# Sorting network of a graph kernel: write each stage into a second buffer instead of in place, write the last stage as interleaved pairs, and scale the edge values before they are transposed

### What is the reference?

```python
h = jnp.maximum(_layernorm(x, axis=-1), 0.0)          # x: 12500 x 64
row, col = src, dst                                    # 400000 edges, sorted by dst
for t in range(2):
    m_input = jnp.concatenate([h[col], h[row], edge_weight1], axis=1)
    messages = m_input @ msg_W[t].T + msg_b[t]
    agg = jax.ops.segment_sum(messages, row, num_segments=12500)
    h = _gru_cell(agg, h, gru_Wih[t], gru_bih[t], gru_Whh[t], gru_bhh[t])
return x + h
```

### What does the change do?

- Each stage of the network reads one room (a buffer of both planes) and writes the minima and maxima into another. ScalarE no longer copies minima back; it carries the places that a stage doesn't compare into the new room. The waits are by stage and plane.
- The last stage of the merge writes the regrouped order itself, and the last stages of all write the interleaved pairs, so the four copies that did this are gone.
- ScalarE's side jobs are dealt out anew, one kind (at times two) behind each wide step; HIGH and LOW are done in halves.
- attr is multiplied by its unit on VectorE, which takes one more operation per group, and then transposed; before, a matmul with a scaled identity did both.
- In the preparation the folding of the weights now comes ahead of the words.

```diff
-                dve.wait_ge(attrs_in, 80)
-                nc.vector.tensor_scalar(units[:, 1:2], units[:, 1:2], 2.0 ** -27, None, ALU.mult).then_inc(unit_ready, 1)
...
                 dve.wait_ge(gate_w, 3 * ROUNDS)
...
+                dve.wait_ge(attrs_in, 80)
...
+                step(nc.vector.tensor_scalar(units[:, 1:2], units[:, 1:2], 2.0 ** -27, None, ALU.mult))
+                nc.vector.tensor_scalar(units[:, 0:1], units[:, 1:2], 2048.0, None, ALU.mult)
+                step(nc.vector.tensor_scalar(scratch, attr_in, units[:, 2:3], 2.0 ** 27, ALU.mult, ALU.mult))
...
+        here = [planes[:, v, 0:SORTED] for v in range(2)]
+        there = [dst_i[:].bitcast(F32), attr_room[:, 0:SORTED]]
+        final = planes[:].rearrange("p v n -> p (v n)")[:, 0:2 * SORTED].rearrange("p (n v) -> p n v", v=2)
...
-        def packed(t, blocks, run):
-            return t[:, 0:blocks * run].rearrange("p (b x) -> p b x", b=blocks)
-
-        by_residue = late[:].rearrange("p v (b a) -> p v b a", b=4)
-
-        def in_residues(v):
-
-            return planes[:, v, 0:SORTED].rearrange("p (a b) -> p b a", b=4)
-
...
+                return t[:, at:at + run].rearrange("p (o x) -> p o x", o=1)
+            return t.rearrange("p (c x) -> p c x", x=run)[:, at // run:at // run + 2 * blocks - 1:2, :]
+
+        def to_residues(t, at, blocks, run):
+
+            return t.rearrange("p (b a) -> p a b", b=4)[:, at // 4:at // 4 + 2 * blocks - 1:2, :]
+
+        def in_residues(t, rows, at, run):
+            return t.rearrange("p (b a) -> p b a", b=4)[:, rows, at:at + run]
+
+        def in_pairs_at(v, rows, at, run):
+            return final[:, :, v].rearrange("p (a b) -> p b a", b=4)[:, rows, at:at + run]
...
+        def left_in_order(stage):
+
+            free = [True] * SORTED
+            for place, reach, blocks, run in stage:
+                for at in (place, place + reach):
+                    for b in range(blocks):
+                        free[at + 2 * run * b:at + 2 * run * b + run] = [False] * run
...
+        def stages():
+
+
+            n, now, other = 0, here, there
+            for k, stage in enumerate(STAGES):
+                last = k == len(STAGES) - 1
+                to, other = (late_rooms, other) if last else (other, now)
+                put = to_residues if last else in_order
+                ops = []
                 for place, reach, blocks, run in stage:
-                    yield n, before, blocks, run, [runs(planes, v, at, blocks, run) for v in range(2) for at in (place, place + reach)]
+                    ops.append((n, blocks * run, [[f(t[v], at, blocks, run) for f, t in ((in_order, now), (put, to)) for at in (place, place + reach)]
+                                                  for v in range(2)]))
                     n += 1
+                yield ops, [[(in_order(now[v], *left), put(to[v], *left)) for left in left_in_order(stage)] for v in range(2)]
+                now = to
+            other = here
+            for k, stage in enumerate(LAST_STAGES):
+                last = k == len(LAST_STAGES) - 1
+                to, other = other, now
+
+                def put(v, *where):
+                    return in_pairs_at(v, *where) if last else in_residues(to[v], *where)
+
+                ops = []
                 for low, high, shift, run in stage:
-                    blocks = len(range(4)[low])
-                    yield n, before, blocks, run, [by_residue[:, v, rows, at:at + run] for v in range(2)
-                                                   for rows, at in ((low, 0), (high, shift))]
+                    at = [(low, 0, run), (high, shift, run)]
+                    ops.append((n, len(range(4)[low]) * run, [[in_residues(now[v], *where) for where in at] + [put(v, *where) for where in at]
+                                                              for v in range(2)]))
                     n += 1
+                yield ops, [[(in_residues(now[v], *left), put(v, *left)) for left in left_in_residues(stage)] for v in range(2)]
+                now = to
...
+        PER_JOB = 13
         SUMS = 4
-        SQUARES = SUMS - (-NT // 12)
-        ROOT = SQUARES - (-NT // 12)
-        HIGH = ROOT + 1 - (-NT // 8)
-        LOW = HIGH + 2
-        assert len(WIDE) - ROOT - 2 >= NB - EARLY and WIDE[LOW] < FIRST_STEPS
-
-        def some(job, at, to, n):
-            return range(min(job * n + at, NT), min(job * n + to, NT))
+        MEAN = SUMS - (-NT // PER_JOB)
+        SQUARES = MEAN + 2
+        VAR = SQUARES - (-NT // PER_JOB)
+        ROOT = VAR + 2
+        NORMS = ROOT + 3
+        HIGH = NORMS - (-NT // 8)
+        LOW = HIGH + 4
+        BUSY = [*range(SUMS, MEAN), *range(SQUARES, VAR), HIGH, HIGH + 1, LOW, LOW + 1]
+        COUNTING = [job for job in range(MEAN, len(WIDE)) if job not in BUSY][:NB - EARLY]
+        assert len(COUNTING) == NB - EARLY and WIDE[LOW + 1] < FIRST_STEPS - 1
+
+        def some(job, n):
+            return range(min(job * n, NT), min(job * n + n, NT))
 
...
+                def job_of(job):
+
+                    half = slice(0, NT // 2) if job in (HIGH, LOW) else slice(NT // 2, NT)
                     if job < SUMS:
                         stray_job(job)
...
+                        nc.scalar.activation(parts[:, half, 0:H], h[:, half, 0:H], ACT.Copy).then_inc(sums_done, 1)
...
+                    if job in COUNTING:
...
-                        nc.scalar.activation(by_residue[:, 1], in_residues(1), ACT.Copy).then_inc(regrouped, 1)
-                        act.wait_ge(regrouped, 2)
-                    act.wait_ge(lows_ready[0], n + 1)
-                    act.wait_ge(highs_ready[0], n + 1)
-                    nc.scalar.activation(low_a, packed(lows[0][n % 2], blocks, run), ACT.Copy).then_inc(lows_back[0], 1)
-                    act.wait_ge(lows_ready[1], n + 1)
-                    act.wait_ge(highs_ready[1], n + 1)
-                    nc.scalar.activation(low_b, packed(lows[1][n % 2], blocks, run), ACT.Copy).then_inc(lows_back[1], 1)
...
+                        count_below(EARLY + COUNTING.index(job))
+                    if NORMS <= job < HIGH:
+                        normed(some(job - NORMS, 8))
+
+                steps_done, moves_done = 0, [0, 0]
+                act.wait_ge(words_ready, 3)
+                act.wait_ge(pads_ready, 2)
+                for ops, moves in stages():
+                    if ops[0][0] == FIRST_STEPS - 1:
+                        act.wait_ge(stray_ready, 4)
+                        act.wait_ge(low_ready, 2)
+                    if ops[0][0] == LAST_STEP:
+                        for v in range(2):
+                            act.wait_ge(passed[v], 2 * steps_done)
+                            act.wait_ge(carried[v], moves_done[v])
+                    for v in range(2):
+                        wait(act, passed[v], 2 * steps_done)
+                        wait(act, carried[v], moves_done[v])
+                        for source, target in moves[v]:
+                            nc.scalar.activation(target, source, ACT.Copy).then_inc(carried[v], 1)
+                        moves_done[v] += len(moves[v])
+                    steps_done += len(ops)
+                    for n, _, _ in ops:
+                        if n in WIDE:
+                            job_of(WIDE.index(n))
 
             @block.vector
             def _(dve):
...
-                    wait(dve, lows_back[0], max(before, n - 1))
-                    wait(dve, highs_ready[0], before)
-                    nc.vector.tensor_tensor(packed(lows[0][n % 2], blocks, run), low_a, high_a, ALU.min).then_inc(lows_ready[0], 1)
-                    wait(dve, lows_back[1], max(before, n - 1))
-                    wait(dve, highs_ready[1], before)
-                    nc.vector.tensor_tensor(packed(lows[1][n % 2], blocks, run), low_b, high_b, ALU.min).then_inc(lows_ready[1], 1)
-                    dve.wait_ge(lows_ready[0], n + 1)
-                    nc.vector.tensor_tensor(high_a, low_a, high_a, ALU.max).then_inc(highs_ready[0], 1)
-                    dve.wait_ge(lows_ready[1], n + 1)
-                    nc.vector.tensor_tensor(high_b, low_b, high_b, ALU.max).then_inc(highs_ready[1], 1)
...
+                        for v, (low, high, low_to, high_to) in enumerate(places):
+                            wait(dve, carried[v], moves_done[v])
+                            wait(dve, passed[v], 2 * steps_done)
+                            nc.vector.tensor_tensor(low_to, low, high, ALU.min).then_inc(passed[v], 1)
+                            nc.vector.tensor_tensor(high_to, low, high, ALU.max).then_inc(passed[v], 1)
...
-                sp.wait_ge(paired, 2)
                 sp.dma_start(sorted_dram[FRONT:FRONT + C * SORTED, :].rearrange("(w t) v -> w t v", w=C), pairs[0:C, :, :]).then_inc(sorted_out, 16)
...
                         nc.tensor.transpose(ps_src[k % 2][0:SLOTS, i * C:(i + 1) * C], apart[g % 2][0:C, s - GROUPS[g][0], :], ident[0:C, 0:C])
```

(163 more changed lines are left out.)

27 lines of the change are left out of this document (removed).

### What does the profiler show before the change?

The page is one execution under the profiler, slowest core; times in us unless marked ns, Lnnn a source line. Parts: engine busy times, 40 slices in busy tenths (PEclk is TensorE's granted clock), DMA queues, the critical chain, the costliest instruction groups (busy, mean ns, idle before and its releaser), DMA issues. The chain is left out here.

```text
span 2527.2 us, 126687 instructions
## 1 busy us (share of the span) xinstructions
PE 1680.1 (66%) x47358; PEld 1542.1 (61%) x47358; DVE 2189.5 (87%) x3764; ACT 2095.5 (83%) x4268; POOL 616.9 (24%) x853
## 2 busy tenths in 40 slices
PE   0000000000055799999999999968899999999996
PEld 0000000000022589999999999967899999999996
DVE  7888878899534689999999999967799999999996
ACT  4777896888523689999999999968899999999996
POOL 1000000000160234545454445430122222222222
PEclk9999999999999999999999999989999999999998
DMA  6000002110130466666666666636566676777673
GB/s 133 5 0 0 0 0 59 24 23 14 64 89 12 156 210 220 226 222 230 225 227 226 226 228 226 222 126 228 201 240 240 240 239 241 240 240 241 241 240 119
DMA packets 175418, 400.71 MB, mean 159 GB/s; under 512 B 73071, under 2 KB 76789, under 8 KB 174855
## 3 DMA queue, kind: packets, MB, share of 16 engines
q1 hardware_dynamic: 116907, 204.17, 25.2%
q0 software_dynamic: 57296, 195.19, 22.9%
q10 hardware_dynamic: 1132, 0.27, 0.1%
HBM read 384.63 MB, written 14.57 MB: 158 GB/s over the span
## 5 line engine op out<-in xcount | busy, mean ns | idle before, releaser
L1148 ACT ACTIVATE rows<-ps_rows 128x512 f16<-128x512 f32 x2744 | 1450.3, 636 | 67.2 <-PE ps_rows L1071 43.5
L1088 PE MATMUL ps_sum<-rows,src 128*64 128x132 f16 (+1 forms) x21952 | 1153.7, 225 | 31.1 <-ACT rows L1148 16.0
L1088 PEld LDWEIGHTS ps_sum<-rows,src 128*64 128x64 f16 x21952 | 904.0, 142 | 44.0 <-ACT rows L1148 24.4
L1241 DVE TENSOR_TENSOR src<-iota_units,src_lane 128x2048 f16<-128x2048 f16 (+1 forms) x784 | 862.4, 1100 | 40.6 <-PE ps_sum L1088 40.4
L1071 PE MATMUL ps_rows<-rows_next,dst 128*64 128x128 f16 x10976 | 548.5, 220 | 27.2 <-DVE dst L1232 20.5
L1071 PE MATMUL ps_rows<-rows_now,dst 128*64 128x128 f16 x10976 | 543.3, 219 | 20.4 <-DVE dst L1232 10.0
L1232 DVE TENSOR_SCALAR dst<-lanes,lane_no 128x2048 f16<-128x2048 f16 (+1 forms) x784 | 533.0, 680 | 3.4 <-DMA lanes<-lanes_dram 3.2
L808 PE MATMUL ps_src<-ident,late 112*64 112x112 f32 x98 | 38.8, 396 | 701.5 <-DVE taken L882 701.5
L808 PEld LDWEIGHTS ps_src<-ident,late 112*64 112x64 f32 x98 | 12.6, 129 | 728.8 <-issue 690.0
L1071 PEld LDWEIGHTS ps_rows<-rows_next,dst 128*64 128x64 f16 x10976 | 413.5, 112 | 50.2 <-issue 25.7
L1071 PEld LDWEIGHTS ps_rows<-rows_now,dst 128*64 128x64 f16 x10976 | 409.0, 111 | 43.5 <-issue 15.2
(11 more groups left out here) (185 smaller groups left out, 2122.1 us busy)
## 6 DMA issues: line engine op xcount, KB each, us to landing
lanes<-lanes_dram POOLq DMA_DIRECT2D x294, 512.0 KB, 4.7
lanes<-lanes_dram SPq DMA_DIRECT2D x294, 512.0 KB, 4.6
lanes<-lanes_dram POOLq DMA_DIRECT2D x98, 256.0 KB, 4.1
lanes<-lanes_dram SPq DMA_DIRECT2D x98, 256.0 KB, 3.8
rows_now<-parts_dram SPq DMA_DIRECT2D x112, 32.0 KB, 1.7
rows_next<-parts_dram SPq DMA_DIRECT2D x112, 32.0 KB, 3.7
parts_dram<-rows_now SPq DMA_DIRECT2D x1, 3136.0 KB, 16.2
sorted_dram<-planes SPq DMA_DIRECT2D x1, 3136.0 KB, 11.7
```

The source lines that it names most:

```text
L1088: last = nc.tensor.matmul(ps_sum[b][at, 0:width], hot[:, at], row, start=(j == 0), stop=(j == J - 1))
L1148: nc.scalar.activation(rows[:, (u + NU * b) % ring, 0:n, 0:2 * H], cut(ps_rows[(u + NU * b) % 4][:])[:, 0:n, :], ACT.Copy).then_inc(rows_r ...
L1241: nc.vector.tensor_tensor(src1[q][:, 0:len(units)], iota_units[:].rearrange("p (o l) k -> p o l k", o=1) .broadcast_to([P, len(units), P, ...
```

### How fast was the old version?

| | before |
|---|---|
| time, median of 3 | 2527.45 us (2527.44 to 2528.83) |
| profiled execution | 2528.77 us, its span 2527.2 us |
| VectorE busy over the span | 2189.5 us |
| ScalarE busy over the span | 2095.5 us |
| first and last instruction of the network on VectorE | about 59 us and 664.4 us |
| VectorE's waits for another engine there, all ten kinds (34.3 + 8.0 + 7.1 + 6.9 + 6.6 + 2.7 + 2.6 + 2.4 + 2.2 + 1.3) | 74.1 us |
| ScalarE's copies of minima, L658 and L661, 160 in all | 230.6 us (79.5 + 79.5 + 35.8 + 35.8) |
| the store of the pairs is issued | 672.45 us |
| TensorE turns the slots (first to last) | 710.1 to 835.6 us |

### What happened to the run time?

New time over old: 0.9497, so faster.

The changed kernel takes 2400.35 us (median of 4 runs, 2397.96 to 2405.07), the kernel before 2528.14 us (4 runs, 2527.44 to 2529.11). The ratio is 0.9497, 95% interval 0.948 to 0.9513: 128 us less, where 82 were forecast. The profiled execution took 2400.32 us, its span 2398.8 us.

A forecast was written before the change was run, and what follows sets the result against it. VectorE was taken to bound the network, where the change acts. Minus 54, 3, 7 and 23, plus 5, made minus 82 us, so 2445 us, 8 times in 10 between 2428 and 2470 us.

The forecast's parts named there:

- The step on the turning of the slots: Turning of the slots: attr as a transpose takes 0.33 us like src, not 0.56, for 98 slots: minus 23 us.
- plus 4 for the extra VectorE operation: Turning: one more VectorE operation per group, about 1.0 us, stands ahead of TensorE: plus 4 us.
- The step on the waits: Sorting network: of VectorE's 74.1 us of waits, nearly all for ScalarE, 20 us stay and 54 come off.
- The estimate of 100 us for ScalarE's copies of the places that a stage doesn't compare: Network: ScalarE loses 230.6 us of copies and gains the uncompared places, put at 100 us from the same time per element.
- minus 3.4 us for VectorE's regrouping: Network: VectorE's own regrouping copy of 3.4 us goes, besides the waits; the sum counts it as minus 3.
- minus 7 for the pairs: End of the network: the pairs no longer need the 6.7 us ScalarE copy ahead of the store: minus 7 us.
- The step on the folding: Preparation: the folding of the weights, moved ahead, waits a little for TensorE: plus 1 us.
- The rounds: The rounds behind the turning: untouched by the change, so no term in the sum.

### Why was the prediction right in its direction and wrong in its size?

The forecast was 2445 us, 2428 to 2470. The kernel took 2400.35, below the range. It was faster for the reasons named, but the two largest terms were too small.

- **The step on the turning of the slots failed, by 32 us.** (A slot is one 112x112 matrix of src and one of attr, 98 in all, which TensorE turns in packs of four.) It held that TensorE needs 0.33 us for the src transpose and 0.56 us for the attr matmul of a slot, and that attr as a transpose would take 0.33 too: minus 23 us, plus 4 for the extra VectorE operation. Measured were minus 52.3 us in the turning and plus 0.8 ahead of it. The plus 4 was about right: 1.0 us ahead of the turning, and 3.5 us more idle time of TensorE within it (41.3 against 37.8). So the term that was mis-sized is the matmul made a transpose, 23 us where about 56 were measured (52.3 + 3.5). The 0.33 us was no price of a transpose. It was 0.19 us, plus what TensorE lost in going over from a transpose to a matmul; the matmul's 0.56 likewise held 0.37 and the loss of going back. With attr turned by a matmul again and the extra operation gone with it, and nothing else undone, the stretch from the first transpose to the rounds went from 86.8 back to 139.2 us and the kernel to 2445.96 us. With the same matmuls, but the four transposes of a pack ahead of its four matmuls, it took 102.7 us. So 36.5 of the 52.4 us come from not mixing the kinds and 15.9 from the single pass, with the extra operation's 3.5 us already off. Against a second identity the transposes kept their pitch of 0.19 us, which leaves the change between a transpose and a matmul in two passes, and not the operand, as the cause.
- **Part of those 36.5 us is TensorE's clock**, of which the forecast said nothing. With the kinds apart TensorE went over to its faster level within each group. A transpose took 0.39 us up to about 643 us and 0.26 us from there; in the second group, where the granted clock is on record, it read 0.50 at first and 0.93 behind that. With the four matmuls behind the four transposes a pack fell from 2.57 to 1.42 us. The lower of the two levels, 1.2 GHz, and the upper, 2.4 GHz, are a factor of two apart, as are the pitches (0.19 and 0.10 us). With the kinds in turn the transposes stayed at 0.40 us to the end of the turning. At 2.57 against 3.57 us a pack, 25 packs, the separation alone is worth 25 us; the other 11.5 is what the level adds. The Trainium skill says the opposite of one point (TensorE: Matmul & The Clock Gate, "Part 4: PE-mode transpose"): in transpose mode the clock's upper level doesn't engage. Here it rose with nothing but transposes on TensorE (0.39 to 0.26 us each, granted clock 0.50 to 0.93), and the trace decides.
- **The step on the waits had the right mechanism and the wrong size.** It left 20 us of waits between VectorE and ScalarE in the sorting network and took off 54, because in the layer norm stages ScalarE would have 7 to 8 us of work against VectorE's 7. In the network VectorE stood still for 73.9 us before (537.1 busy of the 611 from 54 to 665 us) and for 0.7 us after (538.3 of the 539 from 61 to 600 us): 73 us off, not 54. What counts is when a result is wanted. Before, the next minimum needed ScalarE's copy of the last one, so a 3.3 us job in between stopped VectorE, and ScalarE then waited for VectorE. Now what ScalarE carries is wanted a stage, about 7 us, later, and the backlog of one stage is made good in the next. With 114.6 us of extra copies put on ScalarE the waits came only to 5.1 us and the network to 544.6 us, against 538.8 without them and 618.3 before. ScalarE was then busy for 457.7 us of the network (484.8 before, 357.3 in the changed kernel). In the stretch where it was fullest, 100.7 of 102 us, VectorE worked 100.2 us, where before it had worked 83.0 of 104 beside 96.4 of ScalarE's. So ScalarE's smaller load saved little of them. Nor was it the larger distance in the layer norm chain: with each step of the chain one stage sooner the network took 538.8 us again. The change also deals out ScalarE's side jobs anew, and no run put the old dealing back. In that fullest stretch it is the same in both kernels, a count of 3.3 us and eight rows to normalise behind each wide stage, and there 21.1 us of waits before (19.8 + 1.3) went to none:

```profile
DVE dst_i L718 <- ACT planes L658: 19.8, 11, 3.9
DVE attr_room L721 <- ACT planes L661: 1.3, 2, 0.6
```

For the rest of the 73 us the share of the new dealing isn't shown.

- **The estimate of 100 us for ScalarE's copies of the places that a stage doesn't compare held**: the six groups of them add up to 108.6 us (20.8 + 20.6 + 20.5 + 20.3 + 13.3 + 13.1).
- **The copies around the network**: minus 3.4 us for VectorE's regrouping and minus 7 for the pairs were forecast, and both are gone. That the last stage would cost more when it writes the pairs was left out. Its 8 operations follow each other 1.61 us apart where they took 1.00, and the 4 operations that write the regrouped order take 3.27 us each for 1788 elements where others take 2.02. That is about 9 us back (554.9 us of minima and maxima against 545.8). It fits the Trainium skill (SBUF — State Buffer, "Door 1: The DMA port swizzle"), by which an access that goes over to a new 16-byte line pays extra. The trace agrees for these operations (1.78 against 1.08 us for 896 elements, 32 bytes apart). For VectorE's plain copies it points the same way: one that wrote 32 bytes apart took 3.40 us for 3584 elements and one that read 16 bytes apart 3.45, where other operations with one input took 2.02 to 2.08 us for 3572 elements in order. No run has the same copy in order.
- **The step on the folding, plus 1 us, missed by 6.** It looked only at TensorE's part; the wait was for the load of the biases (6.4 us), which was hidden as long as the folding came last. With the folding last again the network started at 54.3 us and not 61.0. In one other execution with the new order that load came in time and the network started at 55.6 us.
- **The rounds** were to stay as they were. They took 1678.0 us before and 1673.7 after, and between 1664.6 and 1676.4 us in the other kernels, whose rounds are the same. So minus 4.3 says nothing.

The main cause of the measured 128 us: 79.4 us in the network, nearly all of it (73 us) VectorE's waits for ScalarE, which ended when its results were no longer wanted by the next operation; and 52.3 us in the turning, where TensorE no longer changes between transposes and matmuls (36.5 us, with what the faster clock gave) and takes attr in one pass (15.9).

How the 36.5 us divide between the change of kind and the clock rests on the packs' pitches and was not run by itself.

### What carries over to other kernels?

Where two engines hand results to and fro, look at how soon each result is wanted, not only at how full the engines are: two engines may be stopping one another while neither is full (here 78 and 77 us busy of 100), and a second buffer that puts the need a stage later removes that without taking work away. A pitch read between instructions of two kinds is no price of either; before it is used for a kernel with one kind, find the same instruction behind its like. And an operation moved forward brings the wait for its own inputs with it, loads included.

### What did the runs show of the hardware that was not expected?

- A float32 transpose of 112x112 follows another after 0.19 us, and a matmul follows a transpose after 0.32 us; a transpose follows a matmul (of two passes) after 0.57 us, where matmuls among themselves took 0.37 us each, worked out from the pack of 2.57 us ((2.57 - 3 x 0.187 - 0.32 - 0.57) / 3).
- The clock in the profile's windows reads 1.00 in stretches where the durations say otherwise. The windows of the kernel after, in the turning:

```profile
638.00:643.00 5.00, 4.67 (x26) 4.43 (x26) 1.81 (x5) 1.40 (x4) 3.85 (x4) 1.00 0.26 70
643.00:648.00 5.00, 2.75 (x25) 2.19 (x22) 3.07 (x8) 4.09 (x9) 3.71 (x5) 1.00 0.34 93
...
658.00:663.00 5.00, 4.88 (x27) 4.63 (x28) 1.75 (x6) 1.55 (x5) 3.78 (x5) 0.50 0.32 86
663.00:668.00 5.00, 2.74 (x23) 2.32 (x21) 2.91 (x8) 3.81 (x9) 3.78 (x5) 0.93 0.34 93
```

The first and the third hold the same work at the same pace (26 and 27 instructions, 4.67 and 4.88 us busy), one at 1.00 and one at 0.50. So the reading of the first is that of no change recorded so far, not of the upper level; the 1.00 of the whole turning of the kernel before is to be read with the same care.
